# Moving a layer's third projection and convolution behind its row maxima in a metaformer block

## The chip, the cores and the metric

One core of one Trainium2 chip runs the whole program in one launch. The metric is the device time of one execution in microseconds (us); the kernel before took 811.03 us as the median of 3 runs (808.89 to 811.58). The profile is one further execution of its own.

## What is computed

The input `x` holds 1024 tokens (a 32 x 32 image) of 384 channels. The first half of the block is attention with a convolution in it:

```
q, k, v = layer_norm(dwconv3x3(split(_ln_c(x) @ w_qkv.T + b_qkv)))      # 12 heads of 32
attn = softmax(q k^T / sqrt(32) + rel_h + rel_w)                        # 1024 x 1024 per head
x = x + (attn @ v + q) @ w_proj.T + b_proj
```

The second half is a router over nine experts with a GELU network in each, added to `x` again. The change touches the attention only.

## The kernel before

The 12 heads are worked in three groups of four (`GH`), 0 to 2. A group has a **front** (projections, convolutions, norms and the tables of the relative positions) and a **window** of 32 steps (`STEPS`), in which TensorE (PE) makes scores and ScalarE (ACT) their exponentials. The front of group g+1 is interleaved by step numbers with the window of group g; the front of group 0 runs alone. So the program is: first front; window A (scores of group 0, front of group 1); window B (scores of group 1, front of group 2); last window (scores of group 2, the projection and the first work of the experts); then the experts. In a step PE makes two score tiles, then the front's work for that step, then matmuls of earlier probabilities with v or with ones (`values`, `sums`), and **maxima**: score tiles made once more only so that VectorE (DVE) can take row maxima (L1451), which enter the scores as an extra column of q. Each group has 64 such tiles: 32 *late* ones of its second half of tokens, in its own window over steps 0 to `LATE_TO`, and 32 *early* ones of its first half, in the window before over steps 20 to 31.

Every engine runs its own list in order; the lists come from Python loops and the table of step numbers. Front and maxima share three PSUM banks (`AUX`) in a fixed rotation, the order of `JOBS` (L131 on): a tile may be written only when the reader of the tile three places earlier is done. So a late VectorE holds up PE's next projection, and the exponentials behind it.

What the front does, by the names that the prediction uses:

- `QKV_AT`: PE projects q, k, v (L839), ACT copies them into an image (L1205) and writes the first tap of the convolution (L1219); DVE adds the other eight taps (`convolve`, L1470). q and v share `image[0]` and `conv[0]`.
- `CENTER_AT`: PE centers the convolved heads in two halves (L848); ACT copies each half (L1185) and writes its squares (L1186), which DVE sums (`statistics`, L1484). q and k have one buffer `sq` of one half, so ACT waits for DVE's sum before each half.
- DVE takes roots, scales by them and adds the shift (`normalise`, L1513 and L1515); for v the root is POOL's (`v_root`, L695).
- At step 8 PE turns q (L866) and makes its relative tables in eight tiles at steps 8 and 9 (L876, L878); ACT copies them out (L1267), SP stores them to memory and loads them back skewed (L519, L523).
- ACT writes the high halves of the relative rows (`rel_hi`, step 13, L1189) and of k (step 17); DVE writes the low halves (`low`, L376).
- SP turns the finished rows by DMA (`turn`, L482, `turn_q2`, L491): `q1` and `k1` before a group's maxima, `q2`, which carries the row maxima, head by head before its scores.

In the front of group 0 and the others alike, DVE's order before is: q's convolution, q's statistics and norm, k's convolution, four taps of v, k's statistics and norm, four taps of v, the three low halves (`lows`), the early maxima.

## Time and profile before

| | |
|---|---|
| median of 3 runs | 811.03 us |
| the profiled execution | 814.12 us, span from first to last instruction 812.2 us |
| PE busy | 701.2 us, 86% of the span |
| DVE busy | 549.7 us, 68% |
| ACT busy | 359.9 us, 44% |
| POOL busy | 90.9 us, 11% |
| granted TensorE clock, mean | 0.945 |
| first front, until the first scores | 0 to 112.8 us |
| window A | 112.8 to 239.2 us |
| window B | 239.2 to 368.4 us |
| last window | from 368.4 us |

A share of busy time says little here, as the front and the windows have different limits; the sections are told apart by their place in time. In a timeline row the bracket at the end says how long the engine stood idle before it and which work it waited for. A granted clock of 1.0 is TensorE at 2.4 GHz, half of that is 1.2 GHz.

### The profile page before, as it was taken

How to read it: one execution, taken by the hardware profiler on the slowest of the kernel's cores; microseconds unless marked ns; L12 is line 12 of the kernel's file. 1: busy time of each engine (PE TensorE's matmuls, PEld its weight loads, DVE VectorE, ACT ScalarE, POOL GpSimd, SP SyncE). 2: the span in 40 equal slices, each digit the busy share in tenths (PEclk: the TensorE clock that was granted, in tenths of full speed). 3: DMA queues.
4: the chain of work that ended last, by engine and by line, in shares of the span. 5: the costliest groups of instructions: out<-in, count | busy, mean ns of one | idle time of the engine just before them, and what ended most of it. 6: DMA issues, size and time to landing. Idle time of an engine off the chain costs nothing. (4 is left out here: it accounts for less than half of the span.)

```text
span 812.2 us, 11381 instructions
## 1 busy us (share of the span) xinstructions
PE 701.2 (86%) x4144; PEld 390.6 (48%) x4144; DVE 549.7 (68%) x796; ACT 359.9 (44%) x647; POOL 90.9 (11%) x106
## 2 busy tenths in 40 slices
PE   3671679797999686889989898999999999999985
PEld 3351324342323241223223454645788887878863
DVE  4599797789879969887755176446165657566564
ACT  3356224447444265534465324023066556564640
POOL 2511200001300101141001000120000000000003
PEclk9986789998999998999999898999999999999998
DMA  4005810055130034618340020195089999999835
GB/s 121 16 26 136 161 20 13 1 144 105 36 65 14 6 119 78 166 22 237 82 146 1 1 87 1 30 369 165 10 317 349 365 358 367 362 349 370 304 127 165
DMA packets 109682, 118.06 MB, mean 145 GB/s; under 512 B 59389, under 2 KB 101897, under 8 KB 109513
## 3 DMA queue, kind: packets, MB, share of 16 engines
q1 hardware_dynamic: 107625, 111.43, 43.5%
q0 software_dynamic: 2016, 6.10, 2.1%
q8 instruction: 24, 0.39, 0.2%
q14 instruction: 17, 0.14, 0.1%
HBM read 91.06 MB, written 13.86 MB: 129 GB/s over the span
## 5 line engine op out<-in xcount | busy, mean ns | idle before, releaser
L1331 ACT ACTIVATE prob_T<-S 128x512 f32<-128x512 f32 x192 | 104.2, 598 | 119.6 <-PE S L915 119.2
L1451 DVE TENSOR_REDUCE row_max<-AUX 128x1 f32<-128x512 f32 x192 | 123.7, 686 | 41.3 <-PE AUX L896 40.5
L915 PE MATMUL S<-stack_q,stack_k 128*128 128x512 f16 x384 | 103.2, 391 | 13.3 <-ACT prob_T L1331 13.3
L1470 DVE SCALAR_TENSOR_TENSOR conv<-image,taps,conv 128x1024 f32<-128x1024 f32 x72 | 92.3, 1283 | 14.1 <-ACT conv L1219 12.5
L1575 DVE SCALAR_TENSOR_TENSOR w_lo<-stage,w_hi 128x1536 f16<-128x1536 f32 x48 | 81.9, 1754 | 17.3 <-ACT w_hi L1303 17.3
L1654 DVE TENSOR_SCALAR hh<-gelu 128x512 f16<-128x512 f32 x69 | 29.4, 426 | 85.7 <-ACT gelu L1387 72.6
L896 PE MATMUL AUX<-stack_k,stack_q 128*128 128x512 f16 x192 | 70.0, 402 | 18.0 <-DVE row_max L1451 12.6
L1022 PE MATMUL DEN<-w_hi,hh 128*128 128x384 f16 x204 | 68.1, 334 | 5.2 <-DVE w_lo L1575 2.4
L915 PEld LDWEIGHTS S<-stack_q,stack_k 128*128 128x128 f16 x384 | 35.3, 100 | 75.4 <-ACT prob_T L1331 25.6
L1303 ACT ACTIVATE w_hi<-stage 128x1536 f16<-128x1536 f32 x48 | 68.5, 1504 | 3.2 <-DMA stage<-in_L_ffn_W 3.1
L1022 PE MATMUL DEN<-w_hi,hl 128*128 128x384 f16 x204 | 68.1, 334 | 0.0
L1022 PE MATMUL DEN<-w_lo,hh 128*128 128x384 f16 x204 | 67.8, 333 | 0.0
L1101 PE MATMUL S<-sx_T,w 128*128 128x128 f32 x576 | 65.7, 276 | 0.2 <-ACT sx_T L1378 0.2
L1101 PEld LDWEIGHTS S<-sx_T,w 128*128 128x128 f32 x576 | 65.3, 192 | 0.8 <-ACT sx_T L1378 0.4
L839 PE MATMUL AUX<-x_or_xn,w_T 128*128 128x512 f32 x108 | 54.6, 652 | 11.2 <-DVE row_max L1451 9.2
L896 PEld LDWEIGHTS AUX<-stack_k,stack_q 128*128 128x128 f16 x192 | 18.9, 100 | 93.6 <-issue 38.1
L932 PE MATMUL OT<-prob_T,v_sb 128*32 128x512 f32 x384 | 53.2, 629 | 0.0
L944 PE MATMUL DEN<-prob_T,ones 128*32 128x512 f32 x384 | 52.6, 623 | 0.0
L1655 DVE SCALAR_TENSOR_TENSOR hl<-gelu,hh 128x512 f16<-128x512 f32 x69 | 47.8, 692 | 2.4
L1387 ACT ACTIVATE gelu<-S,b_s 128x128 f32<-128x128 f32 x96 | 27.3, 370 | 44.4 <-PE S L1101 40.8
L848 PE MATMUL AUX<-center,conv 128*128 128x128 f32 x144 | 22.5, 311 | 25.7 <-issue 24.6
L839 PEld LDWEIGHTS AUX<-x_or_xn,w_T 128*128 128x128 f32 x108 | 21.6, 208 | 37.0 <-issue 32.0
(233 smaller groups left out, 1012.1 us busy)
## 6 DMA issues: line engine op xcount, KB each, us to landing
w<-in_L_ffn_W SPq DMA_DIRECT2D x48, 768.0 KB, 5.8
stage<-in_L_ffn_W SPq DMA_DIRECT2D x48, 768.0 KB, 7.0
rel_rows<-rel_or_w SPq DMA_DIRECT2D x12, 392.0 KB, 2.9
rel_or_w<-rel_rows SPq DMA_DIRECT2D x24, 128.0 KB, 3.2
slot_in<-bp_row SPq DMA_DIRECT2D x15, 192.0 KB, 2.5
normed_or_o<-slot_in SPq DMA_DIRECT2D x15, 192.0 KB, 7.2
slot_out<-normed_or_o POOLq DMA_DIRECT2D x14, 192.0 KB, 5.7
rel_or_w<-in_L_conv_w_qkv SPq DMA_DIRECT2D x3, 576.0 KB, 4.9
```

Of the source, the lines that this page charges most:

```text
L839: mm = nc.tensor.matmul(bank[:, :], w_T[:, ty, k, :], xn_T[:, k, h * HALF:(h + 1) * HALF], start=(k == 0), stop=(k == KD - 1))
L896: nc.tensor.matmul(bank[:, :], stack_q1[p][:, r, t * P:(t + 1) * P], stack_k1[p][:, r, h * HALF:(h + 1) * HALF], start=True, stop=True).th ...
L915: mm = nc.tensor.matmul(S[:, u % SB, :], k[:, r, t * P:(t + 1) * P], q[:, r, h * HALF:(h + 1) * HALF], start=(k is not stack_k2), stop=(k ...
L932: mm = nc.tensor.matmul(OT[r * HD:(r + 1) * HD, :], v_sb[g % 2][:, t, r, :], prob_T[:, (GH * M + r) % PROBS, j, :], start=(t == 0), stop=( ...
L944: mm = nc.tensor.matmul(DEN[r * HD:(r + 1) * HD, :], ones32[:, :], prob_T[:, (GH * M + r) % PROBS, j, :], start=(t == 0), stop=(t == NT - ...
L1022: mm = nc.tensor.matmul(out, l, r, start=(first and n == 0), stop=(last and n == len(pairs) - 1))
L1101: mm = nc.tensor.matmul(slot_banks[b][f // FB][:, f % FB * P:(f % FB + 1) * P], w1[buf][:, k, f * P:(f + 1) * P], sx_T[:, b, k, :], start= ...
L1303: nc.scalar.activation(w2_hi[buf][:, j, :], stage[:, j, :], ACT.Copy, scale=W_SCALE).then_inc(w2_hi_split, 1)
L1331: nc.scalar.activation(prob_T[:, N % PROBS, j, :], S[:, u % SB, :], ACT.Exp).then_inc(probs_ready, 1)
L1451: nc.vector.tensor_reduce(row_max[:, r, t, h:h + 1], AUX[b][:, :], AX.X, ALU.max).then_inc(aux_done[b], 1)
L1470: ins = nc.vector.scalar_tensor_tensor(cv, shifted, taps[:, ty, k:k + 1], cv, ALU.mult, ALU.add)
L1575: nc.vector.scalar_tensor_tensor(to, src, W_SCALE, high, ALU.mult, ALU.subtract).then_inc(signal, 1)
```

## The change

Late maxima are spread over steps 0 to 15, two a step, and no longer over 0 to 11. v is projected at steps 14 and 15 and no longer at 7 and 8, its convolution runs whole behind the low halves, and it is centered at 22 and 23 and no longer at 20 and 21. The squares of q and k get a buffer for each half. The two high halves of the relative rows are split over steps 13 and 14, that of k comes at step 16, and the low half of k behind those of the relative rows. SP turns the last two heads of `q2` later: the third behind the loads of the relative rows, the fourth behind the turns of `q1`.

```diff
-QKV_AT, CENTER_AT = (0, 2, 7), (5, 12, 20)
+QKV_AT, CENTER_AT = (0, 2, 14), (5, 12, 22)
-QT_AT, REL_AT, REL_HI_AT, K_HI_AT = 8, (8, 9), 13, 17
-LATE_TO, EARLY_FROM = 12, 20
+QT_AT, REL_AT, REL_HI_AT, K_HI_AT = 8, (8, 9), (13, 14), 16
+LATE_TO, EARLY_FROM = 16, 20
-CONV_CUT, V_CUT = 4, 5
+CONV_CUT, V_AT = 4, 17
-GAIN_AT, ROOT_AT = (5, 12), (22, 24)
+GAIN_AT, ROOT_AT = (5, 12), (24, 26)
-        sq = sa("sq", [P, HT, GH, HD])
+        sq = sa("sq", [P, 2, HT, GH, HD])
-            return sq_v[:, h, :, :, :] if ty == 2 else sq[:, :, :, :]
+            return sq_v[:, h, :, :, :] if ty == 2 else sq[:, h, :, :, :]
...
-                    for r in range(GH - 1):
+                    for r in range(GH - 2):
                         turn_q2(g - 2, 1, r)
...
-                    turn_q2(f - 1, 1, GH - 1)
+                    turn_q2(f - 1, 1, GH - 2)
...
                     turn("q1", stack_q1[p], r)
+                if f:
+                    turn_q2(f - 1, 1, GH - 1)
...
-                if n < 4 and 6 * g + n:
-
-                    act.wait_ge(squares_read, 6 * g + n)
+                if ty == 1:
+                    act.wait_ge(squares_read, 6 * g + h + 1)
+                elif ty == 0 and g:
+                    act.wait_ge(squares_read, 6 * (g - 1) + 3 + h)
...
-                    if ty == 0:
-                        maxima(g - 1, CENTER_AT[0] + 2)
+                    if ty < 2:
+                        maxima(g - 1, CENTER_AT[ty] + 2)
...
                     step(nc.vector.tensor_tensor(src, src, by, ALU.mult))
                     yv = cent[ty][:, :, :, :]
+                    maxima(g - 1, CENTER_AT[ty] + (3 if ty else 2))
...
-                convolve(2, g, 1, V_CUT)
                 statistics(1, g)
                 normalise(1, g)
-                convolve(2, g, V_CUT)
+                maxima(g - 1, LATE_TO)
                 lows(dve, g)
+                convolve(2, g, 1, TAPS, V_AT, CENTER_AT[2])
```

First place: DVE in the first front, from k's shift to the first early maxima. `conv` is v's buffer here, `ts_q` and `ts_k` are the rows whose low halves are written. Before:

```order
L1515 TENSOR_TENSOR cent<-cent,shift 128x1024
L1470 SCALAR_TENSOR_TENSOR conv<-image,taps,conv 128x1024 x4
L376 TENSOR_TENSOR ts_k<-cent,ts_k 128x8x4x32
L376 TENSOR_TENSOR ts_q<-rel_or_w,ts_q 128x8x4x32 x2
L1451 TENSOR_REDUCE row_max<-AUX 128x1 x8
```

Now:

```order
L1517 TENSOR_TENSOR cent<-cent,shift 128x1024
L376 TENSOR_TENSOR ts_q<-rel_or_w,ts_q 128x8x4x32 x2
L376 TENSOR_TENSOR ts_k<-cent,ts_k 128x8x4x32
L1471 SCALAR_TENSOR_TENSOR conv<-image,taps,conv 128x1024 x7
L1452 TENSOR_REDUCE row_max<-AUX 128x1 x2
L1471 SCALAR_TENSOR_TENSOR conv<-image,taps,conv 128x1024
```

Seven of v's eight taps stand between the low halves and the first early maximum; before, four stood ahead of the low halves, four further up, and none behind them. Windows A and B have the same order there.

Second place: PE in window A, steps 7 and 8 up to the first relative table. L915 and L917 are scores, L839 and L841 projections, L896 and L898 maxima, L944 and L946 the sums with ones, L866 and L868 turn q. Before:

```order
L915 MATMUL S<-stack_q,stack_k 128x512 x4
L839 MATMUL AUX<-x_or_xn,w_T 128x512 x3
L896 MATMUL AUX<-stack_k,stack_q 128x512 x2
L944 MATMUL DEN<-prob_T,ones 32x512 x4
L896 MATMUL AUX<-stack_k,stack_q 128x512
L915 MATMUL S<-stack_q,stack_k 128x512 x4
L839 MATMUL AUX<-x_or_xn,w_T 128x512 x3
L866 MATMUL AUX<-ident,cent 128x128 x8
L876 MATMUL AUX<-table,q_T 128x140
```

Now:

```order
L917 MATMUL S<-stack_q,stack_k 128x512 x4
L898 MATMUL AUX<-stack_k,stack_q 128x512
L946 MATMUL DEN<-prob_T,ones 32x512 x4
L898 MATMUL AUX<-stack_k,stack_q 128x512
L917 MATMUL S<-stack_q,stack_k 128x512 x4
L868 MATMUL AUX<-ident,cent 128x128 x8
L878 MATMUL AUX<-table,q_T 128x140
```

Both halves of v's projection are gone from here, and so is one maximum of step 7; the projections stand at steps 14 and 15.

Third place: ACT in window A, from the exponentials of steps 10 to 12 on. L1331 and L1332 are exponentials, `sq` the squares, `image` and `conv` v's image and first tap. Before:

```order
L1331 ACTIVATE prob_T<-S 128x512 x6
L1185 ACTIVATE cent<-AUX 128x512
L1186 ACTIVATE sq<-AUX 128x512
L1331 ACTIVATE prob_T<-S 128x512 x2
L1185 ACTIVATE cent<-AUX 128x512
L1186 ACTIVATE sq<-AUX 128x512
L1189 ACTIVATE ts_q<-rel_or_w 128x8x4x32 x2
L1331 ACTIVATE prob_T<-S 128x512 x8
L1189 ACTIVATE ts_k<-cent 128x8x4x32 x2
```

Now:

```order
L1332 ACTIVATE prob_T<-S 128x512 x2
L1187 ACTIVATE cent<-AUX 128x512
L1188 ACTIVATE sq<-AUX 128x512
L1191 ACTIVATE ts_q<-rel_or_w 128x8x4x32
L1332 ACTIVATE prob_T<-S 128x512 x2
L1207 ACTIVATE image<-AUX,b_qkv 128x16x32
L1191 ACTIVATE ts_q<-rel_or_w 128x8x4x32
L1332 ACTIVATE prob_T<-S 128x512 x2
L1207 ACTIVATE image<-AUX,b_qkv 128x16x32
L1221 ACTIVATE conv<-image,taps 128x1024
L1332 ACTIVATE prob_T<-S 128x512 x2
L1191 ACTIVATE ts_k<-cent 128x8x4x32 x2
```

The second piece begins at the exponentials of step 13. The exponentials of step 14 now stand behind one copy of relative rows and no longer behind two, and v's image and first tap stand between the copies.

## Rows read from the trace of the kernel before

**Rows 1.** Stretches of overlapped windows: length, busy time (instructions) by engine, clock, DMA

```profile
112.80:146.30 33.50, 29.78 (x121) 11.50 (x120) 27.95 (x46) 14.06 (x24) 2.35 (x1) 0.90 0.06 13
146.30:162.50 16.20, 11.15 (x47) 5.68 (x46) 11.00 (x14) 7.44 (x12) 0.00 (x0) 0.89 0.00 0
162.50:190.30 27.80, 21.34 (x125) 8.56 (x123) 24.85 (x37) 15.47 (x24) 2.36 (x1) 0.89 0.51 120
...
198.90:239.20 40.30, 39.21 (x217) 13.82 (x215) 31.46 (x48) 19.51 (x35) 6.26 (x2) 1.00 0.31 63
239.20:275.90 36.70, 31.02 (x153) 10.92 (x152) 32.71 (x49) 14.94 (x26) 2.35 (x1) 1.00 0.11 20
...
292.10:319.90 27.80, 21.33 (x125) 8.55 (x123) 24.85 (x37) 15.47 (x24) 2.36 (x1) 0.89 0.48 120
...
328.50:368.40 39.90, 34.25 (x196) 10.95 (x193) 35.02 (x48) 15.87 (x29) 13.19 (x3) 0.96 0.43 98
368.40:402.60 34.20, 33.01 (x193) 10.15 (x193) 27.92 (x47) 15.65 (x30) 3.13 (x12) 1.00 0.60 176
```

**Rows 2.** Timeline of PE: start, length, line, work, [idle before and what ended it]

```profile
121.78 4.50 PE L839 MATMUL AUX<-x_or_xn,w_T 128*128 128x512 f32 x6 [2.07 <-DVE row_max L1451]
...
141.86 2.74 PE L839 MATMUL AUX<-x_or_xn,w_T 128*128 128x512 f32 x6
...
150.05 4.51 PE L839 MATMUL AUX<-x_or_xn,w_T 128*128 128x512 f32 x6 [2.77 <-DVE row_max L1451]
...
154.40 1.04 PE L866 MATMUL AUX<-ident,cent 128*128 128x128 f32 x8
...
187.48 1.04 PE L915 MATMUL S<-stack_q,stack_k 128*128 128x512 f16 x2 [6.46 <-ACT prob_T L1331]
...
344.01 0.39 PE L896 MATMUL AUX<-stack_k,stack_q 128*128 128x512 f16 x1 [2.45 <-DVE row_max L1451]
```

**Rows 3.** Timeline of ACT: its waits for squares, copies of relative rows, first tap

```profile
155.44 1.15 ACT L1219 ACTIVATE conv<-image,taps 128x1024 f32<-128x1024 f32 x1
...
182.04 0.60 ACT L1185 ACTIVATE cent<-AUX 128x512 f32<-128x512 f32 x1 [4.66 <-DVE ss L1484]
183.01 3.94 ACT L1189 ACTIVATE ts_q<-rel_or_w 128x1024 f16<-128x1024 f32 x2
...
269.32 0.60 ACT L1185 ACTIVATE cent<-AUX 128x512 f32<-128x512 f32 x1 [4.37 <-DVE ss L1484]
```

**Rows 4.** Timeline of DVE in the first window: q scaled and shifted; v's taps

```profile
148.08 1.23 DVE L1515 TENSOR_TENSOR cent<-cent,shift 128x1024 f32<-128x1024 f32 x1
...
175.96 5.24 DVE L1470 SCALAR_TENSOR_TENSOR conv<-image,taps,conv 128x1024 f32<-128x1024 f32 x4
```

**Rows 5.** Timeline of DVE in the first front, before any scores

```profile
75.13 5.24 DVE L1470 SCALAR_TENSOR_TENSOR conv<-image,taps,conv 128x1024 f32<-128x1024 f32 x4
...
86.34 1.29 DVE L1451 TENSOR_REDUCE row_max<-AUX 128x1 f32<-128x512 f32 x2 [1.09 <-PE AUX L896]
```

**Rows 6.** SP's queue: the eight loads of the relative rows

```profile
171.11 3.78 SPq L523 DMA_DIRECT2D rel_or_w<-rel_rows  x8
```

**Rows 7.** DMA issues of SP: transpositions of q, median us from issue to landing

```profile
stack_q<-ts_q SPq DMA_TRANSPOSE x36, 2.5
```

**Rows 8.** Timeline of ACT in the first front

```profile
72.69 3.98 ACT L1189 ACTIVATE ts_q<-rel_or_w 128x1024 f16<-128x1024 f32 x2
76.56 2.00 ACT L1189 ACTIVATE ts_k<-cent 128x1024 f16<-128x1024 f32 x2
```

**Rows 9.** Timeline of POOL: roots of v and the bias

```profile
341.65 6.25 POOL L695 TENSOR_TENSOR head_rstd<-head_var,neg_half 128x16 f32<-128x16 f32 x2 [26.43 <-DVE head_var L1487]
347.88 6.96 POOL L711 TENSOR_TENSOR x_or_xn<-x_or_xn,bp_row 128x3072 f32<-128x3072 f32 x1
```

**Rows 10.** Timeline of DVE beside that work of POOL

```profile
344.47 0.68 DVE L1530 TENSOR_TENSOR o_raw<-o_raw,den 128x512 f32<-128x512 f32 x1
...
350.93 3.94 DVE L1459 TENSOR_SCALAR ts_q<-row_max 128x4 f16<-128x4 f32 x1
```

More of the change, by code:

```diff
@@ L378, in lows @@
         def lows(eng, g):
-            eng.wait_ge(k_hi_written, g + 1)
-            low(eng, ts_k[1][:, :, :, 0:HD], cent[1][:, :, :, :], ts_k[0][:, :, :, 0:HD]).then_inc(lo_written, 1)
             for c in range(2):
@@ L386, in lows @@
                     ts_q1[:, :, :, cols]).then_inc(lo_written, 1)
+            eng.wait_ge(k_hi_written, g + 1)
+            low(eng, ts_k[1][:, :, :, 0:HD], cent[1][:, :, :, :], ts_k[0][:, :, :, 0:HD]).then_inc(lo_written, 1)
         x_dram = A["x"].rearrange("b h w d -> (b h w) d").rearrange("(t p) d -> p t d", p=P)
@@ L1180, in centered @@
                 b4 = bank[:, :].rearrange("p (t r c) -> p t r c", r=GH, c=HD)
-                n = 2 * ty + h
-                if n < 4 and 6 * g + n:
-                    act.wait_ge(squares_read, 6 * g + n)
+                if ty == 1:
+                    act.wait_ge(squares_read, 6 * g + h + 1)
+                elif ty == 0 and g:
+                    act.wait_ge(squares_read, 6 * (g - 1) + 3 + h)
                 nc.scalar.activation(cent[ty % 2][:, h * HT:(h + 1) * HT, :, :], b4, ACT.Copy)
@@ L1267, in front @@
                         nc.scalar.activation(rel[:, t, :], bank[:, 0:REL_COLS], ACT.Copy).then_inc(done, 1)
-                if n == REL_HI_AT:
+                if n in REL_HI_AT:
                     act.wait_ge(rel_landed, 16 * 2 * RPT * (g + 1))
-                    for c in range(2):
-                        rel_hi(c, g)
+                    rel_hi(REL_HI_AT.index(n), g)
                 if n == K_HI_AT:
```

## The prediction

> **What bounds the kernel now.** I read the shares of the page first: PE is busy 86% of the span, no other engine over 68%. So I looked for the places where PE, the busiest, waits: a table of stretches, then PE's timeline in those with low busy time, then the engine that each wait names. In what follows A's times count from 112.8 and B's from 239.2, where their first scores start. The table [rows 1] shows three poor stretches in each window. Steps 0 to 7 of A take 33.5 us with 29.8 of PE; step 8 takes 16.2 with 11.2 (in B the same, from 275.9 to 292.1); steps 9 to 15 take 27.8 with 21.3. The other stretch shown of A, steps 20 to 31, is PE's own: 39.2 busy of 40.3. Half a microsecond above or below the bounds of a stretch changes nothing here.
>
> PE's waits there [rows 2] have two causes. At 121.78 and 150.05 a projection stood 2.07 and 2.77 us for a bank that VectorE had yet to read, and then ran at half clock: 4.50 us where the same work at 141.86 took 2.74. At 187.48 PE waited 6.46 us for exponentials. ScalarE was late there [rows 3]: it stood 4.66 us for VectorE's sum of the first squares, then copied both relative rows in 3.94, all ahead of step 14's exponentials. VectorE was late since four taps of v, 5.24 us, stood ahead of that sum [rows 4].
>
> **Steps 0 to 8.** q is scaled and shifted at 148.08 + 1.23 = 149.3, 36.5 into A [rows 4]; the turn of q by PE comes only at 154.40 [rows 2], behind v's second projection. The change takes 4 of 18 maxima from VectorE's chain ahead of q; one costs 1.29 / 2 = 0.65 [rows 5], so 2.6. The wait of 2.07 and its half clock (4.50 - 2.74 = 1.8) go as well, since the bank is now one that VectorE reads some 3 us earlier; I pass about 1.7 of these 3.9 to the chain (bounds 0 and 2.1, the wait itself). So q is ready at 36.5 - 4.3 = 32.2, and PE, with no projection there, waits for it some 4 us. From the turn of q to step 9 it took 162.5 - 154.4 = 8.1 us; 1.4 of that was ScalarE at v's image and first tap (1.15 us at 155.44 [rows 3]) and goes; I add 0.7 for half clock after PE's new wait. Step 9 starts at 32.2 + 7.4 = 39.6 instead of 49.7: **A -10.0**. In B step 9 starts at 292.1 - 239.2 = 52.9. There ScalarE also stood 4.37 us for squares [rows 3], which the second buffer ends; 2.5 of it reaches step 9 by the same walk: **B -12.5**.
>
> **Steps 9 to 15**, 27.8 us in both. Out: the 6.46 and about 1.1 of half-clock work behind it. In: v's two projections, 2 x 2.74 = 5.5, and six maxima more than before (eight at steps 12 to 15, two fewer at 9 to 11), at about 0.2 each as matmuls overlap (one alone takes 0.39 [rows 2]), so 1.3. **-0.8 each.** ScalarE copies one relative row (3.94 / 2 = 2.0) ahead of the exponentials of step 14. SP's loads of these rows are issued by 171.11 + 3.78 = 174.9 [rows 6], 12.4 after step 9 began, and land a few us later; ScalarE asks for them 16.7 after it. SP then has one turn of `q2`, four of `q1` and the last of `q2` to issue; that last one is needed at step 19, some 5 us after VectorE's last late maximum, and lands 2.5 after issue [rows 7]. I cost it at nothing, with step 18's work as cover; if it is late, PE waits there and so less at the next point.
>
> **Steps 20 to 31: the price.** VectorE ends the low halves at 73 in A (two of relative rows and one of k, behind ScalarE's copy of k). Then come seven taps of v at 5.24 / 4 = 1.31 [rows 5], 9.2 us, and only at 82 the first early maximum. PE is at step 20 by 75 and needs that bank back for its second maximum of step 21, at 78.7: a wait of 4.0. The work behind it runs at half clock, for which I take 1.4 from 4.50 against 2.74 after a shorter wait. **A +5.4.** B has the same wait but loses one of 2.45 at 344.01 [rows 2] and part of its half clock; **B +2.5.** Steps 16 to 19 stay.
>
> **The first front** has no scores to overlap, and VectorE is its bound; here the move costs. Before, four taps of v filled the time until k was centered, and four the time of ScalarE's copies; the first early maximum was read at 86.34 [rows 5]. ScalarE began its copies of relative rows at 72.69 [rows 8], near the landing of the rows, so it cannot begin earlier. Now v's two images and first tap come between them: 1.15 for the tap, about 0.65 for each image of half its size, 2.5 in all. So 72.7 + 3.98 + 2.5 + 2.00 = 81.2 for the high half of k, 82.4 for its low half, and 91.6 after seven taps: **+5.3**. The eighth tap adds **1.3**. Centering of v, the next weights and the next projection, half of which ran while VectorE had not begun, now stand between the maxima; I take **2.8** for their waits (0 if banks hide them, 4 if each of four shows 1 us). Together **+9.4** (6.6 to 10.6).
>
> **The last window**: steps 0 to 12 take 34.2 us with 33.0 of PE [rows 1]; two maxima a step end most of the 1.2 idle. **-1.0** (0 to -1.2).
>
> **Sum:** -10.0 - 12.5 - 1.6 + 5.4 + 2.5 + 9.4 - 1.0 = -7.8. The profiled execution took 814.1, 3.1 above the median; it would become 806.3, and the median 811.0 becomes **803**. My own range for this case is 798 to 807.
>
> **POOL's port.** v's two roots take 6.25 us of POOL and the bias 6.96 behind them in B [rows 9]. At 350.93 a TENSOR_SCALAR of VectorE on 4 elements a partition lasted 3.94 us and ended with the bias, while a TENSOR_TENSOR at 344.47, inside the roots, took 0.68, as its line takes everywhere [rows 10]. I therefore cost the roots at nothing and leave the bias as it is. The Trainium skill (SBUF — State Buffer, section Who interferes with whom) says that such a scalar operation in a two-port mode, or one with two inputs in SBUF, waits for the whole of a POOL instruction that reads SBUF. The row at 350.93 agrees; the row at 344.47 speaks against it for two inputs. By the rule the change would do harm, as below.
>
> **Rivals.** *More gain, 796 us.* Nothing waits between the first front's maxima (-2.8), and no work runs at half clock behind the new waits (-0.7 x 2 - 1.4 x 2 = -4.2): 803 - 7 = 796. For it: the last stretch shown of B has a clock of 0.96 [rows 1] in spite of its wait of 2.45. Against: both waits that are gone had slow work behind them. Chance 0.20.
> *The roots stop VectorE, 806.5 us.* Centering v two steps later puts the second negated maximum of a front some 3.5 us after v's variance, inside the roots' 6.25. Stopped to their end, VectorE loses 2.8: all of it in the first front, about 0.7 in A where PE has projections to make, none in B where the bias stops it anyway: +3.5. 0.09. This is what the rule of the skill would give.
> *The second buffer frees nothing, 811 us.* The rows land late: ScalarE asks for them 16.7 after step 9 begins, and all the trace says is that they were there when it asked at 183.0, 20.5 after it [rows 3]. At that bound it waits 3.8 in each window, and 803 + 7.7 = 811. It decides if landing takes over 8 us from the last issue; 2.5 for SP's other transfers speaks against. 0.10.
> *Slower, 814 us.* VectorE's chain to q does not shorten: with all maxima still ahead of it or new waits between them, q is ready at 36.5 in A as before, and in B 49.7 - 36.5 = 13.2 ahead of step 9 as in A, at 39.7. Step 9 then starts 7.4 later, at 43.9 and 47.1: gains of 5.8 and 5.8 instead of 10.0 and 12.5, so 803 + 10.9 = 814. It decides if the first projection of k still waits for its bank. VectorE is busy 28.0 of 33.5 us there [rows 1], which leaves it little room. 0.13.
>
> **Numbers.** The forecast has 0.48. A measurement here can tell about 0.3%, 2.4 us, from no change. Faster by more: forecast, more gain and the roots, 0.77; the case at 811 gives 0.10 for the same; slower 0.13. The range 794.5 to 810.0 takes in the forecast, the roots' case and most of the greater gain.
>
> **What would show it.** Right: step 9 some 40 us into A and B; no wait of PE over 2 us between steps 9 and 16; a wait of about 4 us for row maxima at step 21; in the first front seven taps in a row, the first early maximum at 91 to 92 and the first scores near 122. Wrong: first scores under 118, a projection of k that still waits 2 us, ScalarE standing for relative rows, or no wait at step 21.

## The result and the profile after

The changed kernel takes 808.76 us (median of 20 runs, 806.6 to 810.67), the kernel before 811.13 (20 runs, 806.96 to 816.68): a ratio of 0.9968 with a 95% interval of 0.9953 to 0.9984. It is faster, by 2.4 us (0.3%) where 8 were forecast. The profiled execution took 809.01 us with a span of 807.4. The profiled execution of the kernel before had a span of 812.2 and lay 3 us above its median, so the two traces, which the tables below compare, differ by 4.9 us where the medians differ by 2.4.

First the table of stretches of the changed kernel, in the columns of [rows 1]: steps 0 to 8, 9 to 15, 16 to 19 and 20 to 31 of window A, then the same four of window B. The limits are the starts of the score rows.

```profile
120.50:159.40 38.90, 31.77 (x148) 14.95 (x147) 35.22 (x53) 19.33 (x33) 2.36 (x1) 0.89 0.08 21
159.40:185.70 26.30, 26.30 (x143) 11.30 (x142) 22.44 (x37) 17.29 (x27) 2.36 (x1) 1.00 0.45 109
185.70:193.60 7.90, 7.90 (x50) 1.86 (x49) 7.75 (x9) 7.11 (x12) 0.00 (x0) 1.00 0.87 165
193.60:240.50 46.90, 41.52 (x218) 14.84 (x215) 37.33 (x53) 19.64 (x36) 6.14 (x2) 0.93 0.26 46
240.50:282.40 41.90, 35.90 (x179) 15.29 (x178) 40.12 (x56) 20.41 (x35) 2.35 (x1) 0.88 0.14 28
282.40:308.80 26.40, 26.40 (x144) 11.36 (x143) 22.58 (x37) 17.36 (x27) 2.36 (x1) 1.00 0.47 110
308.80:316.60 7.80, 7.80 (x49) 1.82 (x47) 7.65 (x9) 7.14 (x12) 0.00 (x0) 1.00 0.88 163
316.60:365.30 48.70, 37.76 (x197) 11.85 (x194) 43.32 (x53) 15.98 (x29) 12.78 (x3) 0.86 0.35 80
```

Steps 9 to 19 are PE's own now: 26.30 busy of 26.30 and 7.90 of 7.90, where [rows 1] had 21.34 of 27.80. Steps 0 to 8 take 38.9 and 41.9 us in place of 49.7 and 52.9. Steps 20 to 31 became worse: 46.9 and 48.7 us where [rows 1] has 40.3 and 39.9, of which PE idles 5.4 and 10.9, at a clock of 0.93 and 0.86.

The timeline of PE in the changed kernel, with its long waits at the bracket's end:

```profile
86.43 1.46 PE L898 MATMUL AUX<-stack_k,stack_q 128*128 128x512 f16 x3 [18.29 <-DMA stack_k<-ts_k]
92.33 1.21 PE L898 MATMUL AUX<-stack_k,stack_q 128*128 128x512 f16 x2 [4.44 <-DVE row_max L1452]
...
120.46 1.91 PE L917 MATMUL S<-stack_q,stack_k 128*128 128x512 f16 x4
...
152.04 1.97 PE L868 MATMUL AUX<-ident,cent 128*128 128x128 f32 x8 [3.98 <-DVE cent L1517]
...
202.04 0.61 PE L898 MATMUL AUX<-stack_k,stack_q 128*128 128x512 f16 x1 [4.80 <-DVE row_max L1452]
...
325.07 0.61 PE L898 MATMUL AUX<-stack_k,stack_q 128*128 128x512 f16 x1 [4.80 <-DVE row_max L1452]
...
356.12 0.59 PE L898 MATMUL AUX<-stack_k,stack_q 128*128 128x512 f16 x1 [5.57 <-DVE row_max L1452]
356.63 1.94 PE L934 MATMUL OT<-prob_T,v_sb 128*32 128x512 f32 x8
...
358.90 1.91 PE L917 MATMUL S<-stack_q,stack_k 128*128 128x512 f16 x4
...
418.84 3.87 PE L957 MATMUL AUX<-w_T,normed_or_o 128*128 128x384 f32 x6 [2.40 <-DVE normed_or_o L1535]
```

In the first front PE stands 18.29 us until k's rows are turned, and 4.44 more until the first maxima are read. The first scores start at 120.46 (112.83 before). At 152.04 PE waits for q, as the prediction said, at 202.04 and 325.07 for a row maximum, 4.80 each, at step 21. The wait of 5.57 at 356.12, step 29 of B, was in no part of the prediction; behind it one pass over v takes 1.94 and four scores 1.91, half the speed of the same rows elsewhere (1.06 and 1.03). In the last row the projection of the last window waits 2.40, as it did before, but then takes 3.87; before it took 2.20.

The timeline of VectorE in the changed kernel, and of POOL behind it:

```profile
82.34 9.20 DVE L1471 SCALAR_TENSOR_TENSOR conv<-image,taps,conv 128x1024 f32<-128x1024 f32 x7
91.58 1.29 DVE L1452 TENSOR_REDUCE row_max<-AUX 128x1 f32<-128x512 f32 x2
...
113.61 1.21 DVE L1511 TENSOR_TENSOR v_sb<-cent,head_rstd 128x1024 f32<-128x1024 f32 x1
...
315.09 9.19 DVE L1471 SCALAR_TENSOR_TENSOR conv<-image,taps,conv 128x1024 f32<-128x1024 f32 x7
324.32 1.29 DVE L1452 TENSOR_REDUCE row_max<-AUX 128x1 f32<-128x512 f32 x2
...
344.05 0.18 DVE L1460 TENSOR_SCALAR ts_q<-row_max 128x4 f16<-128x4 f32 x1
...
347.72 7.65 DVE L1511 TENSOR_TENSOR v_sb<-cent,head_rstd 128x1024 f32<-128x1024 f32 x1
```

```profile
341.51 6.14 POOL L697 TENSOR_TENSOR head_rstd<-head_var,neg_half 128x16 f32<-128x16 f32 x2 [40.38 <-DVE head_var L1488]
347.61 6.68 POOL L713 TENSOR_TENSOR x_or_xn<-x_or_xn,bp_row 128x3072 f32<-128x3072 f32 x1
```

Seven taps stand in a row, 82.34 to 91.58 in the first front, and the first early maximum is read at 91.58 where 91.6 was worked out (a second run with the same first front, e1_bias below, read it at 90.70, so the match to 0.1 is in part luck); in B they stand from 315.09 to 324.32. The scaling of v at 347.72 takes 7.65 us; the same row takes 1.21 in the first front. It is released by the roots, which end at 341.51 + 6.14 = 347.65, and that is when POOL starts the bias, 347.61 to 354.29. VectorE stands to the end of it, and PE's 5.57 us are the wait for the maxima behind.

### The profile page after: what moved, and what is told of

Read it like the earlier page. It is cut to its first block and busy times, and to the rows that moved or that the text cites. A ratio compares the mean times of both kernels' runs of the same rounds, so it can differ in the third digit from the quotient of the medians.

```text
span 807.4 us, 11384 instructions
## 1 busy us (share of the span) xinstructions
PE 698.4 (87%) x4144; PEld 393.5 (49%) x4144; DVE 552.5 (68%) x796; ACT 360.8 (45%) x647; POOL 91.3 (11%) x106
## 5 line engine op out<-in xcount | busy, mean ns | idle before, releaser
L1332 ACT ACTIVATE prob_T<-S 128x512 f32<-128x512 f32 x192 | 104.8, 596 | 132.3 <-PE S L917 132.1
L898 PE MATMUL AUX<-stack_k,stack_q 128*128 128x512 f16 x192 | 75.2, 412 | 48.4 <-DVE row_max L1452 28.6
L917 PE MATMUL S<-stack_q,stack_k 128*128 128x512 f16 x384 | 103.2, 393 | 0.0
L1471 DVE SCALAR_TENSOR_TENSOR conv<-image,taps,conv 128x1024 f32<-128x1024 f32 x72 | 92.3, 1283 | 14.1 <-ACT conv L1221 12.5
L898 PEld LDWEIGHTS AUX<-stack_k,stack_q 128*128 128x128 f16 x192 | 19.0, 99 | 134.3 <-issue 60.7
L917 PEld LDWEIGHTS S<-stack_q,stack_k 128*128 128x128 f16 x384 | 37.0, 100 | 51.5 <-issue 14.0
L934 PE MATMUL OT<-prob_T,v_sb 128*32 128x512 f32 x384 | 55.3, 652 | 0.0
L946 PE MATMUL DEN<-prob_T,ones 128*32 128x512 f32 x384 | 51.9, 616 | 0.0
L841 PE MATMUL AUX<-x_or_xn,w_T 128*128 128x512 f32 x108 | 48.9, 594 | 0.5 <-DVE row_max L1452 0.3
L1103 PE MATMUL AUX<-sx_T,w 128*128 128x128 f32 x336 | 38.7, 275 | 0.0
L1103 PEld LDWEIGHTS AUX<-sx_T,w 128*128 128x128 f32 x336 | 38.1, 192 | 0.0
```

Of the source, the lines that this page charges most:

```text
L841: mm = nc.tensor.matmul(bank[:, :], w_T[:, ty, k, :], xn_T[:, k, h * HALF:(h + 1) * HALF], start=(k == 0), stop=(k == KD - 1))
L898: nc.tensor.matmul(bank[:, :], stack_q1[p][:, r, t * P:(t + 1) * P], stack_k1[p][:, r, h * HALF:(h + 1) * HALF], start=True, stop=True).th ...
L917: mm = nc.tensor.matmul(S[:, u % SB, :], k[:, r, t * P:(t + 1) * P], q[:, r, h * HALF:(h + 1) * HALF], start=(k is not stack_k2), stop=(k ...
L934: mm = nc.tensor.matmul(OT[r * HD:(r + 1) * HD, :], v_sb[g % 2][:, t, r, :], prob_T[:, (GH * M + r) % PROBS, j, :], start=(t == 0), stop=( ...
L946: mm = nc.tensor.matmul(DEN[r * HD:(r + 1) * HD, :], ones32[:, :], prob_T[:, (GH * M + r) % PROBS, j, :], start=(t == 0), stop=(t == NT - ...
L1103: mm = nc.tensor.matmul(slot_banks[b][f // FB][:, f % FB * P:(f % FB + 1) * P], w1[buf][:, k, f * P:(f + 1) * P], sx_T[:, b, k, :], start= ...
```

## Where the microseconds went

All starts of steps are those of the score rows. "Rest" is the span behind the last window's step 31, the experts, which the change doesn't touch.

| | predicted | measured |
|---|---|---|
| first front | +9.4 | 120.46 - 112.83 = +7.6 |
| A, steps 0 to 8 | -10.0 | 38.91 - 49.64 = -10.7 |
| A, steps 9 to 15 | -0.8 | 26.37 - 27.84 = -1.5 |
| A, steps 16 to 19 | 0 | 7.85 - 8.54 = -0.7 |
| A, steps 20 to 31 | +5.4 | 46.88 - 40.32 = +6.6 |
| B, steps 0 to 8 | -12.5 | 41.93 - 52.89 = -11.0 |
| B, steps 9 to 15 | -0.8 | 26.37 - 27.85 = -1.5 |
| B, steps 16 to 19 | 0 | 7.85 - 8.59 = -0.7 |
| B, steps 20 to 31 | +2.5 | 48.64 - 39.93 = +8.7 |
| last window to step 31 | -1.0 | 81.07 - 81.10 = 0.0 |
| sum | -7.8 | -3.2 |
| rest | 0 | 361.0 - 362.7 = -1.7 |

One line is off by far the most: steps 20 to 31 of B, 6.2 us. The runs that follow test this line and then ask which part of the change brings what. Each was timed beside the kernel before on its chip. The four columns on the right are read from the one profiled execution of each, which can lie some us off the median (that of e6_late_squares took 791.03).

| run | median us | ratio, 95% | first scores | A | B | last to step 31 |
|---|---|---|---|---|---|---|
| before | 811.13 | | 112.83 | 126.34 | 129.26 | 81.10 |
| changed | 808.76 | 0.9968 (0.9953 to 0.9984) | 120.46 | 120.01 | 124.79 | 81.07 |
| e1_bias | 798.64 | 0.9833 (0.9812 to 0.9853) | 120.50 | 120.97 | 116.88 | 79.37 |
| e2_front0 | 798.92 | 0.9830 (0.9806 to 0.9854) | 111.41 | 120.81 | 125.03 | 81.07 |
| e3_squares | 803.09 | 0.9893 (0.9864 to 0.9922) | 110.81 | 123.05 | 125.12 | 82.67 |
| e4_late | 791.97 | 0.9758 (0.9737 to 0.9780) | 112.15 | 116.79 | 120.10 | 81.00 |
| e5_vmove | 828.95 | 1.0213 (1.0169 to 1.0257) | 124.77 | 128.65 | 134.54 | 81.10 |
| e6_late_squares | 786.31 | 0.9683 (0.9641 to 0.9725) | 112.55 | 115.76 | 119.00 | 79.37 |
| e7_late_squares_bias | 789.62 | 0.9732 (0.9688 to 0.9776) | 110.26 | 116.04 | 121.55 | 81.06 |
| e8_all_later | 794.05 | 0.9773 (0.9729 to 0.9816) | 116.01 | 117.75 | 118.76 | 81.07 |
| e9_bias_split | 785.10 | 0.9680 (0.9661 to 0.9700) | 111.72 | 116.12 | 114.31 | 80.84 |
| e10_taps_split | 789.92 | 0.9733 (0.9711 to 0.9755) | 111.19 | 117.03 | 120.99 | 79.37 |
| e11_both | 785.88 | 0.9695 (0.9675 to 0.9715) | 111.13 | 117.05 | 116.49 | 81.00 |
| e12_all_but_v | 786.82 | 0.9713 (0.9690 to 0.9736) | 111.98 | 115.14 | 118.49 | 81.06 |

## Experiments on the changed kernel

**The bias ahead of the roots.** In POOL's list:

```diff
+                    if g == NG - 2 and n == ROOT_AT[0]:
+                        bias()
                     if g < NG - 1:
                         front(g + 1, n)
-                    if g == NG - 1 and n == 0:
-                        bias()
-                    elif g == NG - 1 and n == 8:
+                    if g == NG - 1 and n == 8:
```

> The changed kernel with one edit: POOL adds the bias ahead of v's two roots in window B and no longer behind them. Theory A (the bias stops VectorE): in the changed kernel the scaling of v took 7.65 us at 347.72, beside the bias at 347.61 to 354.29, and 1.21 us in the first front; PE then waited 5.57 at 356.12 and its next rows ran at half clock, some 2.5 us more. With the bias elsewhere the scaling takes 1.2 us, that wait is gone, window B ends 6 to 8 us earlier, and the time is 6 to 8 us less than the changed kernel's 808.8: 801 to 803, ratio to the kernel before 0.988 to 0.990. Theory B (VectorE is late there with or without it, after seven taps in a row): the wait of PE moves to another row maximum, window B gains under 2 us, time 807 to 809. If the bias stops other work where it stands now (a reciprocal or a small scalar operation near 328 to 334), a part of the gain, up to 5 us, is lost again there.

POOL's bias, and VectorE beside and behind it:

```profile
327.41 7.08 POOL L713 TENSOR_TENSOR x_or_xn<-x_or_xn,bp_row 128x3072 f32<-128x3072 f32 x1 [25.16 <-DMA x_or_xn<-in_x]
342.70 6.15 POOL L697 TENSOR_TENSOR head_rstd<-head_var,neg_half 128x16 f32<-128x16 f32 x2 [8.21 <-DVE head_var L1488]
```

```profile
329.85 1.74 DVE L1530 RECIPROCAL den<-den 128x256 f32<-128x256 f32 x1
332.59 1.29 DVE L1452 TENSOR_REDUCE row_max<-AUX 128x1 f32<-128x512 f32 x2 [1.00 <-PE AUX L898]
...
334.98 0.18 DVE L1460 TENSOR_SCALAR ts_q<-row_max 128x4 f16<-128x4 f32 x1
...
348.92 1.22 DVE L1511 TENSOR_TENSOR v_sb<-cent,head_rstd 128x1024 f32<-128x1024 f32 x1
```

The scaling of v takes 1.22, the wait of 5.57 is gone, and B is 116.88 us long in place of 124.79: 7.9 us, theory A's upper end. The bias ran 327.41 to 334.49 and met the end of a tap, reductions and a reciprocal, which took their usual time, and no small scalar operation or later product; the scalar operation at 334.98 starts just behind it. The last window lost no half clock this time (79.37), which adds 1.7. The median is 10 us below the changed kernel's, more than expected.

**The first front as before.** `QKV_AT`, `CENTER_AT` and `ROOT_AT` get v's old values for group 0, and VectorE the old order there:

```diff
...
+                if not g:
+                    convolve(2, g, 1, V0_CUT)
                 statistics(1, g)
                 normalise(1, g)
+                if not g:
+                    convolve(2, g, V0_CUT)
                 maxima(g - 1, LATE_TO)
                 lows(dve, g)
-                convolve(2, g, 1, TAPS, V_AT, CENTER_AT[2])
+                if g:
+                    convolve(2, g, 1, TAPS, V_AT, CENTER_AT[2])
```

> The changed kernel, but in the first front alone v is projected, convolved (four taps ahead of k's statistics, four ahead of the low halves) and centered where the kernel before did. Theory A (the whole move costs 7.6 us in the first front, where no scores hide it): the first scores start at 112.8 or up to 1.5 earlier, as squares have two buffers, instead of 120.46, the windows behind keep their lengths (120.0 and 124.8), and the time is 7.5 to 9 us less than the changed kernel's: 800 to 801.5, ratio to the kernel before about 0.987. Theory B (what the first front gains is lost again, since window A starts with VectorE's convolution of q not yet as far): window A is longer by 3 us or more, time 804 or above.

The first scores of this kernel on PE's timeline:

```profile
111.41 1.91 PE L933 MATMUL S<-stack_q,stack_k 128*128 128x512 f16 x4
```

They start 9.05 us earlier than in the changed kernel, and the windows keep their lengths to 0.8 us. Theory A holds, and the time, 798.92, is a little under its range. The first front's price was 9 and not 7.6: its scores start 1.4 us ahead of the kernel before, as the change has two buffers of squares. That 1.4 is not well shown by itself, as five kernels with the same first front (e6, e7, e9, e10, e11) start their scores anywhere from 110.26 to 112.55. All eight with two buffers and v in its old place there, without the later early maxima of e8, average 111.4, which again leaves 9 for the move of v.

**Early maxima from step 22 on**, v centered at 24, beside the two edits above:

```diff
-QKV_AT, CENTER_AT = (0, 2, 14), (5, 12, 22)
+QKV_AT, CENTER_AT = (0, 2, 14), (5, 12, 24)
...
-LATE_TO, EARLY_FROM = 16, 20
+LATE_TO, EARLY_FROM = 16, 22
...
-GAIN_AT, ROOT_AT = (5, 12), (24, 26)
+GAIN_AT, ROOT_AT = (5, 12), (26, 28)
...
-                for n in range(EARLY_FROM, STEPS):
+                for n in range(OUT_AT, STEPS):
```

> The changed kernel with three edits: the bias ahead of the roots, the first front as in the kernel before (v early there), and in the windows early maxima from step 22 on, v centered at 24 and 25, its roots two steps later. Theory A (what v's move costs in steps 20 to 31 is the wait of 4.8 us for a row maximum behind seven taps, with the half clock behind it): PE has steps 20 and 21 without maxima to fill it, the wait falls under 2 us, windows A and B are 113 to 116 us long instead of 120.0 and, without the bias, 116.9, and the time is 8 to 11 us less than 799 less 9.5 for the bias: 779 to 782. Theory B (VectorE has no room there in any order, so that the wait only moves to later steps): windows of 118 to 120, time 788 to 791.

PE's and VectorE's timelines in this kernel:

```profile
207.46 1.13 PE L866 MATMUL AUX<-center,conv 128*128 128x128 f32 x8 [1.99 <-DVE row_max L1468]
...
330.04 2.05 PE L866 MATMUL AUX<-center,conv 128*128 128x128 f32 x8 [4.09 <-DVE row_max L1468]
```

```profile
187.60 9.22 DVE L1487 SCALAR_TENSOR_TENSOR conv<-image,taps,conv 128x1024 f32<-128x1024 f32 x7
...
201.75 3.53 DVE L1546 RECIPROCAL den<-den 128x256 f32<-128x256 f32 x2
```

The wait of 4.80 at step 21 is gone, but A is 117.75 and B 118.76, as theory B said of it, and the time, 794, is above both forecasts. VectorE still has its seven taps, 187.60 to 196.82, then two reciprocals in a row, 3.53, and PE waits behind these at 207.46 and, 4.09 us, at 330.04. That cannot be put down to VectorE's sum of work alone, since the edit also bunched its reciprocals, moved the early maxima of the first front, whose scores start at 116.01, and left a product of VectorE beside the bias in B, 1.85 us at 326.74 in place of 0.68. What an order of its own for each step would give was not tried.

## Experiments on single parts of the change

**Squares in two buffers alone**, on the kernel before:

```diff
-        sq = sa("sq", [P, HT, GH, HD])
+        sq = sa("sq", [P, 2, HT, GH, HD])
...
-                if n < 4 and 6 * g + n:
-                    act.wait_ge(squares_read, 6 * g + n)
+                if ty == 1:
+                    act.wait_ge(squares_read, 6 * g + h + 1)
+                elif ty == 0 and g:
+                    act.wait_ge(squares_read, 6 * (g - 1) + 3 + h)
```

> The kernel before with one part of the change: a buffer of squares for each half. Theory A (the prediction: ScalarE's waits of 4.66 and 4.37 us for VectorE's sums hold up the exponentials of step 14): PE's wait of 6.46 us at step 15 in both windows shrinks by about 4.5, ScalarE's waits for sums of squares are gone, and the time is 4 to 10 us less, 801 to 807. Theory B (the relative rows, which land at that time, or VectorE's lateness take the place of the wait): PE's wait stays within 2 us of 6.46, the time within 2.4 us of the kernel before.

PE's timeline in window A of this kernel:

```profile
148.03 4.40 PE L839 MATMUL AUX<-x_or_xn,w_T 128*128 128x512 f32 x6 [2.76 <-DVE row_max L1451]
...
181.24 0.61 PE L915 MATMUL S<-stack_q,stack_k 128*128 128x512 f16 x2 [2.34 <-ACT prob_T L1331]
```

The wait of 6.46 for exponentials [rows 2] is now 2.34, theory A; the wait for a bank ahead of v's projection, 2.76 at 148.03, stays as it was. A is 3.3 us shorter and B 4.1; the first front is 2.0 shorter, which is no more than it differs between runs with the same work in it; the last window lost 1.6 to half clock.

**Late maxima over 16 steps alone**, with the order of VectorE's maxima and SP's turns that goes with it; v and the squares stay:

```diff
-LATE_TO, EARLY_FROM = 12, 20
+LATE_TO, EARLY_FROM = 16, 20
-                    for r in range(GH - 1):
+                    for r in range(GH - 2):
                         turn_q2(g - 2, 1, r)
...
-                    turn_q2(f - 1, 1, GH - 1)
+                    turn_q2(f - 1, 1, GH - 2)
...
                     turn("q1", stack_q1[p], r)
+                if f:
+                    turn_q2(f - 1, 1, GH - 1)
...
```

> The kernel before with one part of the change: late maxima over steps 0 to 15, two a step, with the order of VectorE's maxima and of SP's turns that goes with it; v's projection, its convolution, its centering and the one buffer of squares stay. Theory A (VectorE's chain to q is what keeps PE at step 8): q is ready 2 to 4.5 us earlier in each window, step 9 starts about as much earlier (46 instead of 49.6 in A, 49 instead of 52.9 in B), time 3 to 9 us less. Theory B (the gain needs v's projections gone from steps 7 and 8): PE still waits there for banks behind late maxima, step 9 starts within 1.5 us of before, and steps 12 to 15 take the maxima on top: time within 2.4 us of before, or slower.

PE's timeline in window A of this kernel, at steps 8 and 13:

```profile
144.43 1.16 PE L868 MATMUL AUX<-ident,cent 128*128 128x128 f32 x8 [0.47 <-DVE row_max L1453]
...
170.56 0.39 PE L898 MATMUL AUX<-stack_k,stack_q 128*128 128x512 f16 x1 [3.86 <-DVE row_max L1453]
```

This part alone takes 2.4% off (interval 2.2 to 2.6), 20 us beside the 812.24 of the kernel before on its chip, some eight times what the whole change does. Step 9 starts 39.50 into A and 43.24 into B; the changed kernel has 38.91 and 41.93. So v's projections can stay at steps 7 and 8: with two maxima a step, banks are read in time for them (the wait of 2.77 is 0.47 at 144.43, on the turn of q), and q comes as early: VectorE has it shifted 31.5 us into A in both kernels (at 143.7 here, at 152.0 in the changed kernel), 5.0 earlier than before. The expected 3 to 9 us were too few, since step 9 comes not only these 5 us earlier but 10.1 in A and 9.7 in B, as v's projections no longer stand between q and its turn. Steps 9 to 15 gain nothing, 27.71 for 27.85: the wait of 6.46 at step 15 is gone, but six more maxima stand there, and one of 3.86 has come at step 13, at 170.56.

**The move of v alone**, on the kernel before:

```diff
-QKV_AT, CENTER_AT = (0, 2, 7), (5, 12, 20)
+QKV_AT, CENTER_AT = (0, 2, 14), (5, 12, 22)
...
-GAIN_AT, ROOT_AT = (5, 12), (22, 24)
+GAIN_AT, ROOT_AT = (5, 12), (24, 26)
...
-                convolve(2, g, 1, V_CUT)
                 statistics(1, g)
                 normalise(1, g)
-                convolve(2, g, V_CUT)
                 lows(dve, g)
+                convolve(2, g, 1, TAPS, V_AT, CENTER_AT[2])
```

> The kernel before with one part of the change: v is projected at steps 14 and 15, its whole convolution stands behind the low halves, it is centered at 22 and 23, its roots come two steps later; late maxima over 12 steps and one buffer of squares stay. Theory A (the move alone is a loss): the first front ends 8 to 10 us later, at 121 to 123, steps 20 to the end of a window are 6 to 9 us longer as in the changed kernel, VectorE's scaling of v is stopped by the bias in B, and ahead of that each window gains 5 to 8 us (no projection that waits at step 8, no taps ahead of the sums of squares): in all 8 to 16 us slower than the kernel before, 820 to 828, ratio 1.010 to 1.020. Theory B (the move pays for itself in the windows, and the changed kernel lost elsewhere): within 2.4 us of the kernel before, or faster.

PE's timeline at the first early maxima of the first front, and at step 21 of A:

```profile
95.72 1.20 PE L896 MATMUL AUX<-stack_k,stack_q 128*128 128x512 f16 x2 [8.66 <-DVE row_max L1451]
...
215.25 0.61 PE L896 MATMUL AUX<-stack_k,stack_q 128*128 128x512 f16 x1 [8.91 <-DVE row_max L1451]
```

It is 2.1% slower (interval 1.7 to 2.6), a little more than theory A's 8 to 16 us. The first front ends 11.9 us later, 8.66 of it a wait of PE for the first maxima; A is 2.3 longer and B 5.3. Step 9 of A starts at 44.47, so the move does bring q forward by itself, by 5.2 us, and steps 9 to 15 are 2.6 shorter; but at 215.25 PE stands 8.91 us for VectorE, and steps 20 to 31 are 10.4 longer in A.

**The change without the move of v**, that is, also with the high halves at steps 13, 14 and 16 and the other order of the low halves:

```diff
-QT_AT, REL_AT, REL_HI_AT, K_HI_AT = 8, (8, 9), 13, 17
-LATE_TO, EARLY_FROM = 12, 20
+QT_AT, REL_AT, REL_HI_AT, K_HI_AT = 8, (8, 9), (13, 14), 16
+LATE_TO, EARLY_FROM = 16, 20
...
```

> The change without the move of v: late maxima, two buffers of squares, and what goes with them in the change, the high halves of the relative rows split over steps 13 and 14, that of k at step 16, the low half of k behind those of the rows. Theory A (these small moves serve v's projections between them and do nothing by themselves): within 2.4 us of late maxima with two buffers of squares, 784 to 789, ratio 0.965 to 0.971; what separates it from the changed kernel's 808.8 is then the price of moving v, 20 to 25 us. Theory B (they bring a gain of their own, as ScalarE's exponentials of step 14 stand behind 2.0 us of copies in place of 3.9): 3 us or more less than that run.

786.82 us is what late maxima and two buffers of squares take without these moves, 786.31. From there to the changed kernel the first front grows by 8.5, A by 4.9, B by 6.3: the move of v costs 19.7 us in the traces, 22 in the medians.

## Experiments towards a faster kernel

**Late maxima and two buffers of squares** (the two edits shown above, together):

> The kernel before with two parts of the change, late maxima over 16 steps and a buffer of squares for each half; v stays where it was. Theory A (these two parts carry all of the gain, and moving v takes most of it back): first scores at 110 to 111, step 9 at 39.5 in A and 43 in B as with the late maxima alone, the wait of 3.86 us at step 12 that is left there shrinks to under 1, time 782 to 787, ratio to the kernel before 0.963 to 0.970. Theory B (the two remove the same wait): time within 2.4 us of the late maxima alone, 790 to 794.

It is 3.2% faster than the kernel before. Most of theory A holds (step 9 at 39.48 and 42.25), but not its price for the wait at step 13: that is 3.85 still, in both windows, as VectorE reads the maxima of step 12 behind four taps.

**The same, bias ahead of the roots:**

> As the run with late maxima and two buffers of squares, and POOL adds the bias ahead of v's roots. Theory A (the bias stops VectorE wherever a small scalar operation or a product of two arrays in SBUF falls beside it): with v centered at 20 the bias in the kernel before stops a scalar operation for 3.94 us; ahead of the roots it stops none, PE's wait of 3.2 us near step 26 of B goes, and the time is 3 to 6 us less than with those two parts: 777 to 783. Theory B (PE is the bound there by then): within 2.4 us of the run without the edit.

POOL's bias, the variance on VectorE beside it, and PE:

```profile
317.29 6.66 POOL L713 TENSOR_TENSOR x_or_xn<-x_or_xn,bp_row 128x3072 f32<-128x3072 f32 x1 [29.00 <-DMA x_or_xn<-in_x]
```

```profile
317.72 6.27 DVE L1489 TENSOR_SCALAR head_var<-ss 128x32 f32<-128x32 f32 x1
```

```profile
326.43 0.61 PE L898 MATMUL AUX<-stack_k,stack_q 128*128 128x512 f16 x1 [8.54 <-DVE row_max L1453]
```

Neither theory: B is 2.6 us longer. The same edit that took 7.9 us off the changed kernel now puts the bias beside the variance of v, a scalar operation of 0.18 us, which takes 6.27, and PE stands 8.54. The place is no better than the old one; in these runs it was what VectorE had in hand when the bias started that decided.

**The same, bias in eight instructions, in the old place:**

```diff
-                pool.tensor_tensor(x[:, :, :], x[:, :, :], bp_row[:, :].unsqueeze(1).to_broadcast([P, NT, D]),
-                                   ALU.add).then_inc(bias_added, 1)
+                for t in range(NT):
+                    last = pool.tensor_tensor(x[:, t, :], x[:, t, :], bp_row[:, :], ALU.add)
+                last.then_inc(bias_added, 1)
```

> Late maxima over 16 steps and two buffers of squares, v where it was, as in the run of 786.3 us; POOL adds the bias in the old place, behind the roots, but in eight instructions, one for 128 tokens, and no longer in one. Theory A (VectorE stands until the end of the POOL instruction that runs beside it): a small scalar operation of VectorE is stopped for at most one eighth of 6.9 us, 0.9, in place of 3.9, PE's wait of 3.2 us near step 26 of B falls under 0.5, window B is 3 to 6 us shorter than 119.0, and the time 3 to 6 us less, ratio to the kernel before 0.961 to 0.965. Theory B (VectorE waits for as long as POOL has such work queued): the scalar operation still takes about 4 us or more, and the time stays within 2.4 us of that run.

POOL's roots and its eight additions, VectorE beside them, and PE:

```profile
319.18 6.26 POOL L697 TENSOR_TENSOR head_rstd<-head_var,neg_half 128x16 f32<-128x16 f32 x2 [29.35 <-DVE head_var L1490]
325.41 9.00 POOL L714 TENSOR_TENSOR x_or_xn<-x_or_xn,bp_row 128x384 f32<-128x384 f32 x8
```

```profile
321.99 0.68 DVE L1534 TENSOR_TENSOR o_raw<-o_raw,den 128x512 f32<-128x512 f32 x1
...
327.81 0.78 DVE L1462 TENSOR_SCALAR ts_q<-row_max 128x4 f16<-128x4 f32 x1
328.50 1.21 DVE L1513 TENSOR_TENSOR v_sb<-cent,head_rstd 128x1024 f32<-128x1024 f32 x1
```

```profile
330.37 0.39 PE L899 MATMUL AUX<-stack_k,stack_q 128*128 128x512 f16 x1 [0.55 <-DVE row_max L1454]
```

The small scalar operation takes 0.78, theory A; it took 3.94 beside one instruction [rows 10]. The scaling of v at 328.50 takes 1.21, but by luck: it started 0.02 us ahead of an addition, which then took 2.04 instead of about 1.0. In the run with both edits below it started inside an addition and took 2.09. POOL pays, 9.00 us for what took 6.96 [rows 9]. PE's wait of 3.22 there is 0.55, and B is 4.7 us shorter. Of that 1.5 went again in the last window, where the projection of step 21 ran at half clock behind its wait, so that the median is 1.2 us lower, and 1.7 lower than the run without v's move on the same chip, where 3 to 6 were expected. By the ratios, 0.9680 and 0.9683, the edit is not told from none.

**The maxima of step 12 between v's taps:**

```diff
-                convolve(2, g, 1, V_CUT)
+                convolve(2, g, 1, 3)
+                maxima(g - 1, CENTER_AT[1] + 1)
+                convolve(2, g, 3, V_CUT)
```

> Late maxima over 16 steps and two buffers of squares, v where it was; VectorE reads the two maxima of step 12 behind two of v's four taps there and no longer behind all four and a sum of squares. Theory A (the wait of 3.85 us of PE at step 13, with about 2 us of half clock behind it, is there because four taps of 1.31 us stand ahead of the maxima): the wait falls under 1.5 us, windows A and B are 3 to 6 us shorter each, the time 6 to 11 us less: 775 to 780, ratio 0.955 to 0.961. Theory B (VectorE's sum of work up to step 16 is the bound): the wait moves to step 14 or 15 or to the early maxima, time within 2.4 us of the run without the edit.

PE's timeline in window A of this kernel:

```profile
166.38 0.39 PE L898 MATMUL AUX<-stack_k,stack_q 128*128 128x512 f16 x1 [0.62 <-DVE row_max L1453]
...
173.73 0.61 PE L898 MATMUL AUX<-stack_k,stack_q 128*128 128x512 f16 x1 [3.57 <-DVE row_max L1453]
```

The wait of 3.85 became 0.62, and the next maximum waits 3.57: theory B. A is 1.3 us longer than without the edit, B 2.0. **Both edits:**

> Both edits at once, the bias in eight instructions and the maxima of step 12 between v's taps. If both theories A hold the gains add, as they lie in different steps: 9 to 16 us less than the 786 of late maxima and two buffers of squares, 770 to 777, ratio to the kernel before 0.950 to 0.958. If VectorE's whole work bounds the windows by then, under 6 us.

The run gives 785.88, no better than the bias alone. The best of these kernels takes 785 to 787 us, 3% under the one before, and all of them leave v where it was.

## Why the prediction was wrong

The direction and the wide range held the result, the size and the range for the forecast case (798 to 807) did not: 8 us were forecast, 2.4 came. Every sign that the prediction named for being right came all the same, as none of them looked at steps 22 to 31 of B. By its own steps:

- *Steps 0 to 8* were right in size, -10.7 and -11.0 for -10.0 and -12.5, and only half right in their reason. Of the -10.0 only 4.3 was put down to VectorE's maxima and the bank, and the rest to v's second projection, its image and tap no longer standing ahead of q's turn and its tables. Moving v alone does give -5.2 in A. But the late maxima alone give 39.50 - 49.64 = -10.1 with all of v's work in place, so that the move of v had nothing left to bring here.
- *Steps 9 to 19* gained 2.2 a window where 0.8 was predicted. PE has no wait there at all: v's projections and the six maxima more took the place of its waits, at a clock of 1.00 for 0.89.
- *Steps 20 to 31 of A* cost 6.6 for 5.4. The wait was at the step named and 4.80 for 4.0. The rest is slow work behind it: PE was busy 41.5 us for 39.2, at a clock of 0.93 in place of 1.00.
- *Steps 20 to 31 of B* is the step that failed: +8.7 for +2.5. The waits were priced at 4.0 less the 2.45 that goes, and came to 4.80 + 0.57 + 5.57 = 10.9 where there had been 2.45 + 3.20 = 5.65, so 5.3 for 1.6; slow work behind them added 37.8 - 34.3 = 3.5 of PE for 0.9, at a clock of 0.86 in place of 0.96. The prediction said "leave the bias as it is". The bias stayed, but not what stood beside it. Before, VectorE ran into it 3.05 us late, at 350.93 after 347.88, with a small operation, and lost 3.94 - 0.18 = 3.8. In the changed kernel VectorE was ready for v's scaling when the roots ended, so that the end of the roots let go the scaling and the bias at once, and it lost 7.65 - 1.21 = 6.4. With the bias elsewhere B was 7.9 us shorter, and a wait of 4.81 at step 21, as in A, was all of size that was left.
- *The first front* cost 7.6 for 9.4. The first early maximum came as worked out; the waits between the maxima behind it were priced at 2.8 and came to 28.9 - 26.5 - 1.3 = 1.1 (2.0 in e1_bias, with the same first front), from the first maximum's read to the first score, less the tap that stands between.
- *The last window* was 1.7 us ahead at step 21 (49.15 for 50.88) and lost it at once, as the projection behind the same wait of 2.40 took 3.87 for 2.20.

Of the rivals none came. The nearest is that the roots of POOL stop VectorE: the cause was POOL, but the bias and not the roots, and in B and not in the first front. The small scalar operation that this rival saw stopped did fall inside a root, at 108.83 in the first front, at 223.77 in A and at 344.05 in B, and took its usual 0.18 each time.

The prediction weighed a rule of the Trainium skill (SBUF — State Buffer, section Who interferes with whom), that an operation of VectorE with two inputs in SBUF waits for a whole POOL instruction that reads SBUF. The scaling of v at 347.72, two inputs in SBUF and 7.65 us, agrees with the rule for the bias. The prediction set the rule aside for the product at 344.47 [rows 10], which it read as inside the roots. The roots are two instructions, and that product stands on the seam between them, so it tests nothing. In the kernel before, POOL and then VectorE:

```profile
341.65 2.90 POOL L695 TENSOR_TENSOR head_rstd<-head_var,neg_half 128x16 f32<-128x16 f32 x1 [26.43 <-DVE head_var L1487]
...
344.51 3.39 POOL L695 TENSOR_TENSOR head_rstd<-head_var,neg_half 128x16 f32<-128x16 f32 x1
```

```profile
347.57 0.68 DVE L1533 TENSOR_TENSOR normed_or_o<-o_raw,q_T 128x512 f32<-128x512 f32 x1
```

The second root took 3.39 us, where a root with no product beside it takes 2.90: there it was POOL that stood. The product at 347.57 began 0.34 us ahead of that root's end and took its usual 0.68, and no run has one that begins further inside, so whether a root stops a product is not shown. That a root does not stop the small scalar operation, as the bias does, is shown by the rows of 0.18 above. So the roots were rightly costed at nothing, but not by the row that was named for it.

The prediction had a row of the bias stopping VectorE, [rows 10] at 350.93, and used it only for what stood there before; with v's scaling in that place the loss was 6.4 us, 2.6 more than before.

What stays open is whether steps 20 to 31 could take v's convolution in some other order; the one that was tried moved the wait.

## What to carry to other kernels

A change of several parts is best taken apart before it is judged. Here one part took 20 us off, another 9, the two together 24, and the third gave some 20 of them back, so that the sum looked like nearly nothing. Work that moves off a crowded stretch is paid for where it lands, and first of all where nothing overlaps it: the first front, which has no scores, paid 9 us for v's move.

When a transfer or another engine's long instruction stays in place while everything around it moves, ask what will stand beside it now. Cutting the long instruction into eight brought every stop down to 0.9 us or less, where moving it gained in one kernel and lost in another.
